# Last expert unit turned in four DMA transposes, its down weights split between its token tiles, gate shares moved behind the first unit

**Profiler page.** One profiled execution on the slowest core, in us unless ns is written; L12 is line 12 of the kernel. 1 busy time (PEld: TensorE's weight loads), 2 busy tenths in 40 slices (PEclk: granted clock), 3 DMA queues, 4 the chain that ended last, 5 costly groups with the idle time before them and its releaser, 6 DMA issues.

```text
span 985.7 us, 21292 instructions
## 1 busy us (share of the span) xinstructions
PE 950.7 (96%) x7882; PEld 696.2 (71%) x7882; DVE 773.2 (78%) x1039; ACT 781.1 (79%) x1406; POOL 348.1 (35%) x315
## 2 busy tenths in 40 slices
PE   8998999999999999999999999999998999799997
PEld 4555777777878777787777778777786675355553
DVE  5897988888888887878888887878889658656663
ACT  4899999999999999999999998988996536334542
POOL 2456443444444444444344343434540015400000
PEclk9999999999999999999999999999999999899999
DMA  8930100000000000000000000000056340038862
GB/s 275 241 104 12 34 13 1 11 0 11 0 11 0 11 11 0 11 0 11 0 11 0 11 11 0 11 1 13 1 184 203 95 152 1 1 104 233 246 190 54
DMA packets 72060, 56.06 MB, mean 57 GB/s; under 512 B 47248, under 2 KB 59792, under 8 KB 72016
## 3 DMA queue, kind: packets, MB, share of 16 engines
q1 hardware_dynamic: 71584, 55.21, 20.0%
q10 hardware_dynamic: 432, 0.26, 0.1%
HBM read 43.66 MB, written 0.52 MB: 45 GB/s over the span
## 4 chain that ended last, share of the span: by engine, by line
PE 82%; DVE 9%; ACT 4%; issue 3%; DMA 2%; POOL 1%; POOLq 0%; ACTq 0%; DVEq 0%; SPq 0%
PE bank L1548 10%; PE bank L1551 10%; PE bank L1550 10%; PE bank L1358 7%; PE bank L1360 7%; PE bank L1359 7%; PE bank L1512 5%; PE bank L1514 5%; PE bank L1513 5%; PE bank L1493 2%; PE bank L1387 1%; PE bank L1752 1%; PE bank L1753 1%; PE bank L1754 1%; PE bank L1453 1%
## 5 line engine op out<-in xcount | busy, mean ns | idle before, releaser
L656 POOL TENSOR_TENSOR ksq<-ksq 128x512 f16<-128x512 f32 x128 | 162.2, 1267 | 391.7 <-ACT ksq L780 391.7
L1548 PE MATMUL bank<-ctx_hi,p 128*128 128x257 f16 x1024 | 280.9, 274 | 2.4 <-DVE p L1123 1.9
L1551 PE MATMUL bank<-ctx_hi,p 128*128 128x257 f16 x1024 | 278.9, 272 | 0.0
L1550 PE MATMUL bank<-ctx_lo,p 128*128 128x256 f16 x1024 | 277.3, 271 | 0.5 <-issue 0.5
L822 ACT ACTIVATE scores<-bank,r_key 128x256 f32<-128x256 f32 x512 | 200.4, 484 | 0.0
L1094 DVE SCALAR_TENSOR_TENSOR k<-bank,k 128x512 f16<-128x512 f32 x128 | 88.2, 689 | 94.3 <-ACT k L793 94.3
L1123 DVE TENSOR_TENSOR p<-scores,p 128x1024 f16<-128x1024 f32 x128 | 155.8, 1217 | 7.1 <-ACT p L808 5.8
L1115 DVE TENSOR_TENSOR scores<-scores,maxrow 128x1024 f32<-128x1024 f32 x128 | 157.4, 1230 | 0.5
L666 POOL TENSOR_TENSOR r_key<-norm,half_neg 128x4 f32<-128x4 f32 x128 | 150.5, 1176 | 20.1 <-DVE norm L1088 19.3
L842 ACT ACTIVATE scores<-scores 128x1024 f32<-128x1024 f32 x128 | 137.8, 1077 | 10.1 <-DVE scores L1115 8.4
L808 ACT ACTIVATE p<-scores 128x1024 f16<-128x1024 f32 x128 | 134.9, 1054 | 6.9 <-PE bank L1551 6.5
(11 more groups left out here) (191 smaller groups left out, 1500.8 us busy)
## 6 DMA issues: line engine op xcount, KB each, us to landing
gu_raw<-in_L_ffn_w_gate_dram SPq DMA_DIRECT2D x8, 704.0 KB, 5.4
gu_raw<-in_L_ffn_w_up_dram SPq DMA_DIRECT2D x8, 704.0 KB, 6.5
wo_x<-in_L_xattn_Wo_dram SPq DMA_DIRECT2D x1, 4096.0 KB, 14.9
wd_raw<-in_L_ffn_w_down_dram SPq DMA_DIRECT2D x8, 512.0 KB, 7.3
ctx32a<-in_ctx_dram SPq DMA_DIRECT2D x4, 512.0 KB, 9.8
wv<-in_L_xattn_Wq_dram SPq DMA_DIRECT2D x2, 1024.0 KB, 8.8
ctx32b<-in_ctx_dram SPq DMA_DIRECT2D x4, 512.0 KB, 5.5
wd_raw<-in_L_ffn_w_down_dram SPq DMA_DIRECT2D x8, 192.0 KB, 7.6
```

Source lines behind the costliest of these rows:

```text
L656: pool.tensor_tensor(out=ksq16[:, a, 1, :], in0=ksq[:, :], in1=ksq16[:, a, 0, :], op=ALU.subtract).then_inc(s.sq_lo, 1)
L1548: mm(dst[:, 0:CD + 1], p16[:, a, 0, kt, cols], ctx_hi[:, tile, 0:CD + 1], start=j == 0 and kt == 0, stop=False)
L1550: mm(dst[:, 0:CD], p16[:, a, 0, kt, cols], ctx_lo[:, tile, :], start=False, stop=False)
L1551: last = mm(dst[:, 0:CD + 1], p16[:, a, 1, kt, cols], ctx_hi[:, tile, 0:CD + 1], start=False, stop=j == NCH - 1 and kt == PER - 1)
```

**Timings so far.**

| what | us |
|---|---|
| median of 3 runs (lowest to highest) | 987.47 (985.12 to 987.99) |
| the profiled execution's own time | 987.39 |
| its span | 985.7 |
| TensorE busy, share of the span | 950.7, 96% |
| TensorE idle ahead of the down products of unit 0 (start at 880.34) | 1.08, until the DMA transpose |
| TensorE starts unit 2's gate products | 884.25 |
| TensorE starts one down product after another, until unit 9 | every 0.22, 18 a unit |
| last down product of unit 8 starts | 972.47 |
| first and last down product of unit 9 start | 974.93 and 980.30 |
| granted TensorE clock, 972.90 to 974.90, 976.00 to 979.00 | 1.00, 0.50 |
| ScalarE: `h_hi` of unit 9 | 966.53 and 970.11, 0.50 each |
| ScalarE: `wd_hi` of unit 9 | 970.51 to 972.07 |
| VectorE: `h_full`, `h_kept` of unit 9, tile 0 | 965.91 and 967.06 |
| VectorE: `h_full`, `h_kept` of unit 9, tile 1 | 969.49 and 970.64 |
| VectorE: `wd_lo` of unit 9 | 971.59, lasting 1.82 |
| queue's issue of a transpose of twelve blocks, of eight | 1.42, 1.23 |
| output store, issue to landing | 3.8 |

**Computes.**

```python
def _moe_forward(hidden_states, gate_w, w_gate, w_up, w_down, sw_gate, sw_up, sw_down):
    scores = jax.nn.softmax(x @ gate_w, axis=-1)
    topk_w, topk_idx = jax.lax.top_k(scores, K)            # K = 2
    comb = zeros((T, E)).at[jnp.arange(T)[:, None], topk_idx].add(topk_w)
    g = silu(einsum('td,edh->teh', x, w_gate)) * einsum('td,edh->teh', x, w_up)
    routed = einsum('teh,ehd,te->td', g, w_down, comb)
    shared = silu(x @ sw_gate) * (x @ sw_up) @ sw_down
    return routed + shared
x = x + _moe_forward(_layernorm(x), ...)
```

**Patch.** The last unit is turned by four transposes of three blocks, each behind its own wait: high half of tile 0, low half of tile 0, high half of tile 1, low half of tile 1. They count on a semaphore for each tile, and the down products of a tile wait for that tile's alone. The last unit's down weights are split after tile 0's inner values on both engines. The gate shares of both tiles are computed behind both tiles of unit 0 and no longer after each.

```diff
@@ sync engine, turn_hidden(e, a)
                 if e >= 2:
                     sp.wait_ge(s.d_psum, (e - 1) * QT)
+                if e == ALLE - 1:
+                    for t in range(QT):
+                        for part in range(2):
+                            if part:
+                                sp.wait_ge(s.h_kept, e * QT + t + 1)
+                            else:
+                                sp.wait_ge(s.h_hi, e * QT + t + 1)
+                            sp.dma_start_transpose(hT[a][:, part, t, :, :], h16[:, a, part, t, :]
+                                                   ).then_inc(h_last[t], 16)
+                    return
                 sp.wait_ge(s.h_kept, (e + 1) * QT)
                 sp.dma_start_transpose(hT[a].rearrange("p w t j q -> p (w t j) q"),
@@ ScalarE, expert(e, a), in the loop over tiles
                     if t == 0 and later(e, 1) and not is_last(e):
                         gu_hi(e + 1, 1 - a, True)
-                if later(e, 2):
+                    if t == 0 and is_last(e):
+                        wd_hi(e, a, True)
+                if later(e, 2) and not is_last(e):
                     wd_hi(e, a, True)
@@ VectorE, expert(e, a), in the loop over tiles
-                    if is_first(e):
-                        gate_shares(t)
                     if t == 0 and later(e, 1) and not is_last(e):
                         gu_lo(e + 1, 1 - a)
-                if later(e, 2):
+                    if t == 0 and is_last(e):
+                        wd_lo(e, a)
+                if is_first(e):
+                    for t in range(QT):
+                        gate_shares(t)
+                if later(e, 2) and not is_last(e):
                     wd_lo(e, a)
@@ TensorE, e_down(e, a)
-                pe.wait_ge(h_turned[a], 8 * (e - a) + 16)
+                if not is_last(e):
+                    pe.wait_ge(h_turned[a], 8 * (e - a) + 16)
                 pe.wait_ge(s.wd_lo, e + 1)
                 for t in range(QT):
+                    if is_last(e):
+                        pe.wait_ge(h_last[t], 32)
```

More of the change, by code:

```diff
@@ L204, in __init__ @@
         self.h_turned1 = sem("h_turned1")
+        self.h_last0 = sem("h_last0")
+        self.h_last1 = sem("h_last1")
         self.d_psum = sem("d_psum")
@@ L366, in perceiver_layer @@
         h_turned = [s.h_turned0, s.h_turned1]
+        h_last = [s.h_last0, s.h_last1]
         gu_in, wd_in = [s.gu_in0, s.gu_in1], [s.wd_in0, s.wd_in1]
```

**Predicted.** The prediction took TensorE to bound the kernel through the expert stage. The end gives 980.7 - 976.9 = 3.8 us, less 0.2 for the front, so 3.6 and a time of 983.9 us, range 982.0 to 986.3.

**Effect.** Run time stayed within half a per cent, down by 0.30%.

The changed kernel takes 984.00 us (median of 20 runs, 982.83 to 986.18) against 987.48 of the kernel before (20 runs beside it, 985.12 to 989.42). The ratio is 0.9970 with a 95% interval of 0.9964 to 0.9976, which is 3.0 us less, between 2.4 and 3.6. The profiled execution took 984.27, its span is 982.5.

What follows compares the result with a forecast made beforehand.

Steps and rivals of the forecast that it cites:

- The front, forecast as nothing: At unit 0 the 1.08 us wait vanishes, but unit 2's products can't start sooner than 884.25; the wait moves, counted 0.
- The 0.2 us that was subtracted for the front: In the sum, 0.2 us taken off the 3.8 us gained at the end, on account of the front, leaving 3.6.
- The size of a small transpose: In the last unit, a transpose of three blocks was estimated to land after 2.4 to 3 us, with 1.0 for the issue.
- The order of the weight split: In the last unit, the 1.82 us split goes ahead of tile 1's values; tile 0's down products start at 972.7.
- 0.26 us and not 0.35: In the last unit, tile 1's values were to come 0.35 us later, behind the weight split on VectorE.
- No idle at tile 1, forecast as up to 0.6: Ahead of tile 1's last down products, TensorE's idle was to be under 0.6 us, so they run at full clock.
- its 976.9: Time at which tile 1's down products in the last unit were to end, after running 1.95 us at full clock.
- the sum had 3.8: At the end of the kernel, the last down products finish at 976.9 instead of 980.7, 3.8 us sooner.
- 1.8 is the half clock that followed an idle of 2 us: In unit 9's 18 down products before the change, 1.8 of their 5.8 us was put down to the half clock.
- a gain of 3.6: Whole kernel: 3.8 us from the end less 0.2 for the front, giving the forecast of 983.9 us.
- to which the forecast gave 0.62: Whole kernel: chance 0.62 of being faster by over 0.3% (2.96 us); within 0.3% had 0.34, slower 0.04.
- The strongest way to slower: In the last unit, small transposes run one after another at 3.64 us each, end at 981.7, give 990.5; slower had 0.04.

**Why the prediction was right, and where a step was wrong.**

**The main cause.** The kernel became 3.0 us faster (0.9970, interval 0.9964 to 0.9976) because TensorE no longer waits for the transposed inner values of the last expert unit (2.08 us of idle time before, none after). The distance from unit 8's first down product to the last addition to the output fell from 10.24 us to 7.99 at full clock, that is 2.25 of the gain. (The 10.24 is from a second profile of the kernel before, which kept the full clock; the first had 11.91 with the half clock.) With the gate shares put back where they were and only the end changed, that distance was 7.98 and the time ratio 0.9977 (0.9967 to 0.9986).

**The front, forecast as nothing: right.** The forecast said that the 1.08 us wait ahead of unit 0's down products would vanish but come again at unit 2, as VectorE's list is only reordered. It did: unit 1's first multiply on VectorE started 7.83 us after the first silu in both kernels, and TensorE waited 1.11 us for the low half of unit 2's weights instead. The stretch from unit 0's first silu to unit 8's first down product took 98.10 us before and 98.08 after. With the gate shares alone moved the ratio was 1.0002 (0.9992 to 1.0012). The 0.2 us that was subtracted for the front was not there.

**The size of a small transpose, forecast as 2.4 to 3 us to land and 1.0 to issue: right at the low end for the landing, 0.2 too short for the issue.** It landed in 2.4 and took 1.22 to issue. The longer issue cost nothing, as the high half of tile 1 could go 0.1 earlier than forecast. Three blocks in 2.4 us, eight in 3.1 and twelve in 3.7 fit a line of about 2.0 us and 0.14 a block (2.0 + 12 x 0.14 = 3.7). So four small ones in place of one are cheap when they overlap the values' making, as here. The Trainium skill, DMA: Bandwidth & Descriptors, section Anatomy of one DMA, has a fixed part of about 2.0 us for each DMA, fitted on DMAs issued from GpSimd; this line, from transposes issued by the sync engine, agrees with it.

**The order of the weight split, forecast as right behind tile 0: right.** Both edits at the end, the four transposes and the early split of the weights, are needed, and they aren't additive. With the four transposes but the late split, TensorE waited 0.62 us for the weights and the distance was 8.78. With the early split but the one transpose it was 10.48, which is 0.23 longer than with neither at full clock (10.25). Together they give 7.99. Tile 1's values did come later by the split, 0.26 us and not 0.35, and this was hidden by tile 0's 1.95 us of products.

**No idle at tile 1, forecast as up to 0.6: better than forecast.** Tile 1's low half landed by 975.4 and TensorE took it up at 975.57 without a gap, 0.3 us earlier than the forecast had it (its 976.9 less 1.95 of products is 974.95; 975.57 is 974.64 in the time of the kernel before, which reached unit 8's first down product 0.93 earlier). From tile 1's first product to the last addition it then took 2.15 us and not 1.95, so from the first profile of the kernel before to that of the changed one the distance to that addition shrank by 3.92, where the sum had 3.8. The store behind it doesn't count: from the last addition to the end of the span the eight profiles take 4.5 to 5.0 us, whatever the kernel.

**The step that was wrong: "1.8 is the half clock that followed an idle of 2 us", counted in full in the gain of 3.8.** The mechanism of the wait was right, but this term was taken as a fixed price of the kernel before. The half clock was real in the profile that I read: 18 products took 5.75 us at a mean granted clock of 0.70, against 4.07 at 1.00 elsewhere, 1.68 us more. But a second profile of the same kernel had the same 2.08 us of idle and a granted clock of 1.00. So had the kernel with the gate shares moved (2.10 us) and the one with the single transpose put back (2.33 us). One of the four profiles has it, which is too few for a rate. With the idle filled by nine products that nothing needs, the time didn't fall by more than the noise (0.9999, 0.9989 to 1.0008). So the sure part of the gain is 2.25 us and the half clock adds its 1.7 only in the executions that have it; at one in four, an estimate, this would be 2.25 + 0.4 = 2.7, inside the measured 2.4 to 3.6. How the rest of the 3.0 comes about is not shown.

That the forecast of 983.9 met the measured 984.0 so closely is in part luck. It took a gain of 3.6 from a median of 987.5, and the median of before lay 3.5 us above that of after in those 20 runs, while the ratio says 3.0. The kernel before, unchanged, had medians of 986.14 and 986.21 beside the later runs; from there a gain of 3.6 would have ended at 982.6. And whether the gain is over 0.3%, to which the forecast gave 0.62, isn't decided: the interval of 2.4 to 3.6 us has the bound of 2.96 in its middle.

What brings the half clock in one execution and not in the next wasn't shown by any run. It isn't peculiar to the end: at 86 us of the span, in code that is the same in all the kernels, TensorE follows a wait of 1.98 us in all eight profiles. Six of them have a granted clock of 0.50 behind it, and lose 0.5 to 0.9 us there; the two profiles of the kernel before have 1.00. The Trainium skill, TensorE: Matmul & The Clock Gate, section What's actually happening, says that the monitor of TensorE's activity runs free of the program, so that the same kernel switches at other points from run to run. The two profiles of the kernel before, equal in work and idle and different in clock, agree with that but don't prove it.

**The strongest way to slower, four transposes at 3.64 us one after another: it did not happen.** They took 2.3 to 2.4 each and their issues overlapped the landings.

**What to carry to other kernels.**

A wait that vanishes in front of an engine is only a gain if the next thing that this engine needs also comes earlier; where another engine's ordered list makes that next thing, add up its list from the last common point, and if the sum is the same, count zero. A last unit whose products stand alone, as here, is worth cutting by tile, but cut every input of it at once: here the values without the weights left 0.8 us and the weights without the values cost 0.2. Before a half clock is counted in a gain, look whether a second profile of the same kernel has it.

**What the runs showed of the hardware.**

- The granted TensorE clock fell to 0.50 (1.2 GHz) after an idle of about 2.1 us in one profile of the kernel before, and stayed at 1.00 (2.4 GHz) in three other profiles with an idle of 2.08, 2.10 and 2.33 us at the same place. That stretch cost 1.7 us of 985.7.
- The same goes for a wait of 1.98 us at 85 us of the span: behind it the granted clock fell to 0.50 in six of eight profiles and stayed at 1.00 in two. The distance between two VectorE multiplies around it was 4.80 us at full clock and 5.34 to 5.71 with the half clock.
- Single spans mislead at this size: one execution of the kernel before had a span of 982.5 us, the same as the profiled one of the changed kernel, though its end was 2.25 us longer. It had reached the first silu of unit 0 at 869.58 and the other at 871.65, and 0.8 of these 2.1 us came from the half clock at 86 us.
- A DMA transpose from SBUF to SBUF holds the issuing queue almost as long for three blocks (1.22 us) as for twelve (1.42).
